# Squares of queries and keys kept in PSUM, one buffer each, and sine and cosine products a tile ahead, in a transformer block on Trainium2

## The chip, the cores and the metric

The kernel runs on one core of a Trainium2 chip. The metric is device time in microseconds (us) of one execution. Before the change three executions took 519.38 us in the median (519.23 to 521.17). All engine times below come from one further execution that the hardware profiler recorded.

## What is computed

The input is a sequence of 2048 tokens with 128 features. A first part (rotary attention with one head of 128, mask, softmax, residual sum and layer norm) is not touched by the change. The second part runs two layers of windowed attention with 8 heads of 64, each followed by a gated feed-forward part. The change lies in the first step of each of the two layers, where queries, keys and values are projected and the lengths of queries and keys are taken:

```python
def l2norm(t):
    return t / jnp.clip(jnp.linalg.norm(t, axis=-1, keepdims=True), 1e-12)

def _layer(x, wqkv, qs, ksc, wo, lg, lb, w1, b1, w2, b2):
    b, n, _ = x.shape
    h = shift_token(x)
    qkv = h @ wqkv
    q, k, v = jnp.split(qkv, 3, axis=-1)
    ...
    q = l2norm(q) * qs
    k = l2norm(k) * ksc
    q, k = rotary_xpos(q, k)
    o = local_attention(q, k, v)
    ...

for l in range(DEPTH):
    x = _layer(x, ...)
```

`rotary_xpos` forms `q * cos * scale + rotate_half(q) * sin * scale`, and the like for `k`.

## The kernel before, in words

The program is written by hand, one instruction stream per engine, with semaphores between them. Every engine takes its own instructions strictly in the order of the program, so an instruction that waits holds everything behind it on that engine. The tokens are cut into 16 tiles of 128 (`TILES`), one tile to the 128 partitions, and a loop over tiles is unrolled (`each_tile`); `u` is the tile's parity and `l` the layer.

**Projection of tile t (16 per layer).** POOL splits the tile's inputs into a high and a low part (`stage`, L430 and L432), two tiles ahead of TensorE. TensorE makes keys, queries and values, in this order, by three matmuls each into three PSUM banks `3u`, `3u+1`, `3u+2` (`project`, L656 to L658), so banks 0 to 5 alternate between even and odd tiles; before it starts tile t it waits until the keys and values of tile t-2 have been read out. ScalarE then does five instructions per tile (`project`, L888 to L903):

- square the keys out of PSUM into an SBUF buffer `sq` (L893),
- copy the queries to SBUF (L895),
- square the queries into `sq` (L897),
- `root`: square roots of both sums of squares (L907). It takes those of this tile's keys and, because the queries' sum is made a tile late, those of the queries of tile t-2,
- copy the values (L902).

VectorE does four instructions per tile (`project`, L1196 to L1201): `sum_k(t)`, the sum of the keys' squares over each head (L1182); `sum_q(t-1)`, the same for the queries of the tile before (L1188); `invert`, the reciprocal of the roots (L1194), which waits for `root`; and `save_k`, which scales the keys out of PSUM into SBUF (L1176) and waits for that reciprocal. `sq` has two halves, by parity, so ScalarE may be one tile further than VectorE's sums:

```python
                    act.wait_ge(s_proj, 3 * T + 1)
                    after(act, s_ssk, T - 1)
                    act_fn(sq[:, u, INNER:2 * INNER], ps[:, 3 * u + 1, :], ACT.Square).then_inc(s_sqk, 1)
```

**Into the attention.** For the rotation VectorE multiplies by the sine (`times_sin`, L1210, two halves per tile) and POOL by the cosine (`front`, L443, one instruction per tile). Those of tiles 0 and 1 are done while the projection still runs: the order on VectorE is written out at L1214 to L1224, the place on POOL is set by the loop index (11 and 13, L457). After the last tile TensorE transposes keys and queries of tile 0 into PSUM (L675, L676), ScalarE copies them out (L914, L919), and the first scores follow (L698). Scores of odd tiles use PSUM banks 5 and 7, and the products with the values use bank 6.

Of the kernel before, what the change touches and what calls it, by code (L numbers as in the profile page):

```python
# [17 lines left out]
TILES = N // P  # L18
# [3 lines left out]
DH = 64  # L22
PAIRS = HEADS // 2
WINDOW = 64
INNER = HEADS * DH
# [3 lines left out]
GROUPS = N // GROUP  # L29
# [10 lines left out]
def build(nc, x, w_qkv1, rope1, w_qkv, q_scale, k_scale, w_o, ln_g, ln_b, w_1, b_1, w_2, b_2, xpos, out):  # L40
# [7 lines left out]
    with ctx:  # L48
# [57 lines left out]
        x_tok = big[:, 5 * 1024:7 * 1024].rearrange("p (t d) -> p t d", d=D)  # L106
        sq = big[:, 5 * 1024:7 * 1024].rearrange("p (u n) -> p u n", u=2)
        tc1, ts0, tc0 = (big[:, 1024 * a:1024 * (a + 1)].rearrange("p (h d) -> p h d", d=DH) for a in (0, 1, 2))
# [215 lines left out]
        def _(pool):  # L324
# [91 lines left out]
            for l in range(DEPTH):  # L416
# [31 lines left out]
                for t in range(TILES):  # L448
                    if t + 2 < TILES:
                        stage(t + 2, t % 2)  # L450
                    if l and t == 1:
                        pool.wait_ge(s_s, 2 * TILES * l)
                        g.memset(kring[:, :, 3, :], 0.0).then_inc(s_kz, 1)
                        pool.wait_ge(s_tab, 64 * (l + 1))
                    if l and 2 <= t < 10:
                        (scale_sin if t % 2 else scale_cos)(l, t // 2 - 1)
                    if t in (11, 13):  # L457
                        front((t - 11) // 2, TILES * l + (t - 11) // 2, (t - 11) // 2)

# [56 lines left out]
        def _(pe):  # L516
# [122 lines left out]
            for l in range(DEPTH):  # L639
# [45 lines left out]
                def scores(t, T, u):  # L685
                    even = kring[:, :, 0:4:3, :] if u == 0 else kring[:, :, 1:3, :]
                    odd = kring[:, :, u:u + 3:2, :]
                    if t == 0:
                        pe.wait_ge(s_vsv, TILES * (l + 1))
                        pe.wait_ge(s_ks, TILES * (l + 1))  # L690
                        after(pe, s_kz, l)
                    after(pe, s_mx, 8 * (T - 1))
                    pe.wait_ge(s_kev, T + 1)
# [143 lines left out]
        def _(act):  # L837
# [49 lines left out]
            for l in range(DEPTH):  # L887
                def project(t, u):  # L888
                    T = TILES * l + t
                    qk = qk_all[:, bass.ds(t, 1), :, :].rearrange("p o h d -> p (o h d)")  # L890
                    act.wait_ge(s_proj, 3 * T + 1)
                    after(act, s_ssk, T - 1)
                    act_fn(sq[:, u, INNER:2 * INNER], ps[:, 3 * u + 1, :], ACT.Square).then_inc(s_sqk, 1)  # L893
                    act.wait_ge(s_proj, 3 * T + 2)
                    act_fn(qk[:, 0:INNER], ps[:, 3 * u, :], ACT.Copy).then_inc(s_qs, 1)  # L895
                    after(act, s_ss, T - 1)
                    act_fn(sq[:, u, 0:INNER], ps[:, 3 * u, :], ACT.Square).then_inc(s_sq, 1)  # L897
                    act.wait_ge(s_ssk, T + 1)
# [149 lines left out]
        def _(dve):  # L1048
# [120 lines left out]
            for l in range(DEPTH):  # L1169
# [9 lines left out]
                def sum_k(t, u):  # L1179
                    T = TILES * l + t  # L1180
                    dve.wait_ge(s_sqk, T + 1)
                    v.tensor_reduce(ss[:, t, 1, :], sq[:, u, INNER:2 * INNER].rearrange("p (h d) -> p h d", d=DH),  # L1182
                                    AX.X, ALU.add).then_inc(s_ssk, 1)

                def sum_q(t, u):
                    T = TILES * l + t
                    dve.wait_ge(s_sq, T + 1)
                    v.tensor_reduce(ss[:, t + 2, 0, :], sq[:, u, 0:INNER].rearrange("p (h d) -> p h d", d=DH),  # L1188
                                    AX.X, ALU.add).then_inc(s_ss, 1)
# [6 lines left out]
                def project(t, u):  # L1196
                    sum_k(t, u)
                    if t:
                        sum_q(t - 1, 1 - u)
                    invert(rn[:, t], t + 1)  # L1200
                    save_k(t, u)  # L1201
# [11 lines left out]

                each_tile(0, TILES - 2, project)  # L1214
                times_sin(0, TILES * l, 0, 0)
                project(TILES - 2, 0)
                times_sin(0, TILES * l, 0, 1)
                project(TILES - 1, 1)
                sum_q(TILES - 1, 1)
                times_sin(1, TILES * l + 1, 1, 0)  # L1220
                invert(rn[:, TILES:TILES + 2, 0], TILES + 1)
# [188 lines left out]
```

## Time and profile before

| what | us |
|---|---|
| median of three executions | 519.38 |
| the profiled execution, its own time | 520.14 |
| its span, first to last instruction | 518.3 |
| TensorE matmul busy | 452.4 (87% of the span) |
| TensorE weight load busy | 362.2 (70%) |
| VectorE busy | 351.6 (68%) |
| ScalarE busy | 357.1 (69%) |
| POOL busy | 264.0 (51%) |
| projection of layer 0, first matmul to first scores | 128.5 to 171.4 |
| projection of layer 1, first matmul to first scores | 315.9 to 356.7 |

The time of an execution is the span and 1.8 us around it. In the rows below PE is TensorE, PEld its weight loads, DVE VectorE, ACT ScalarE and POOL GpSimd; `ps` is PSUM, and `L1182` is a line of the kernel before. A row of the timeline gives the start in us from the first instruction, the duration in us, the engine, the line, the operation, what it writes and reads, how often, and in brackets how long the engine stood idle before it and what ended that. Instructions of one engine overlap a little, so the step from one start to the next is shorter than the duration. The shares of the whole span mix stages with different limits; the projection is read by itself.

### The profile page before, as it was taken

What the parts mean: (1) busy time and instruction counts of PE and PEld (TensorE: products, weight loads), DVE (VectorE), ACT (ScalarE), POOL (GpSimd) and SP (SyncE); (2) the same over time, 40 slices, a digit from 0 to 9 for tenths busy, and PEclk for the clock granted to TensorE, in tenths of its full rate; (3) what the DMA queues carried; (4) which work ended last, traced back from release to release, by engine and by line L of the source; (5) the groups of instructions that cost most, each with busy time, mean ns of one, the idle gap of its engine ahead of it and who ended that gap; (6) DMA issues with size and microseconds to landing.
All of it is one profiled execution on the core that took longest, in us unless ns stands there. A gap on an engine that the chain in (4) does not pass through costs nothing.

```text
span 518.3 us, 12230 instructions
## 1 busy us (share of the span) xinstructions
PE 452.4 (87%) x4284; PEld 362.2 (70%) x4284; DVE 351.6 (68%) x1117; ACT 357.1 (69%) x1000; POOL 264.0 (51%) x247
## 2 busy tenths in 40 slices
PE   6777889997998699999988899995899999997692
PEld 3456778886776588888875676775788888864471
DVE  2676554557799767777765566997677777646356
ACT  2433443342898788888886967997888888869555
POOL 7653340001235376666634376981766666541961
PEclk9989999998899999999999899998999999998997
DMA  7424400000232522222247001333122222310002
GB/s 250 146 67 81 84 1 0 1 2 0 81 123 101 154 74 84 89 87 82 86 116 130 0 1 41 122 123 111 44 83 83 84 84 83 86 41 0 0 1 82
DMA packets 42184, 37.70 MB, mean 73 GB/s; under 512 B 21986, under 2 KB 28428, under 8 KB 42124
## 3 DMA queue, kind: packets, MB, share of 16 engines
q1 hardware_dynamic: 42124, 36.92, 24.4%
q8 instruction: 35, 0.57, 0.5%
q14 instruction: 25, 0.20, 0.1%
HBM read 27.47 MB, written 9.44 MB: 71 GB/s over the span
## 4 chain that ended last, share of the span: by engine, by line
PE 37%; DVE 33%; ACT 10%; issue 6%; POOL 4%; DVEq 0%; ACTq 0%; POOLq 0%
DVE big L1233 8%; PE ps L698 6%; PE ps L730 5%; PE ps L566 4%; DVE ss L1188 3%; DVE qk_all L1176 3%; DVE ss L1182 3%; PE ps L709 3%; DVE nmax L1071 3%; DVE ot L1245 3%; PE ps L586 2%; ACT big L928 2%; DVE big L1210 2%; PE ps L579 2%; PE ps L786 2%
## 5 line engine op out<-in xcount | busy, mean ns | idle before, releaser
L928 ACT ACTIVATE big<-big,smax 128x128 f32<-128x128 f32 x256 | 99.3, 390 | 19.9 <-DVE smax L1233 19.9
L443 POOL TENSOR_TENSOR big<-qk_all,scaled 128x1024 f32<-128x1024 f32 x32 | 77.1, 2408 | 52.9 <-DVE big L1210 34.0
L466 POOL TENSOR_TENSOR big<-big,sinv 128x1024 f32<-128x1024 f32 x32 | 60.7, 1897 | 37.8 <-DVE sinv L1239 37.7
L675 PE MATMUL ps<-ident,big 128*128 128x128 f32 x256 | 64.9, 293 | 8.0 <-DVE big L1210 2.5
L1233 DVE CUSTOM_DVE_ANT_0 big<-ps,mask,qinv 128x128 f32<-128x128 f32 x240 | 67.6, 347 | 4.1 <-PE ps L698 1.1
L675 PEld LDWEIGHTS ps<-ident,big 128*128 128x128 f32 x256 | 37.2, 145 | 16.5 <-issue 10.0
L928 ACT ACTIVATION_READ_ACCUMULATOR big<-big,smax 128x1 f32 x256 | 48.3, 189 | 0.0
L430 POOL CAST hs_hi<-x 128x128 fp32r<-128x128 f32 x16 | 4.7, 292 | 75.4 <-DVE x L1114 55.1
L586 PE MATMUL ps<-qk_all,big 128*128 128x128 f32 x272 | 37.7, 283 | 5.6 <-ACT big L864 2.8
L870 ACT ACTIVATE big<-ps,bias 128x129 f32<-128x129 f32 (+15 forms) x16 | 18.7, 1169 | 34.4 <-DVE bias L1074 34.4
L709 PE MATMUL ps<-ident,big 128*128 128x128 f32 x256 | 38.9, 274 | 3.5 <-POOL big L466 1.8
L586 PEld LDWEIGHTS ps<-qk_all,big 128*128 128x128 f32 x272 | 33.6, 194 | 11.0 <-DVE big L244 4.2
L934 ACT ACTIVATE big<-ps 128x512 f32<-128x512 f32 x64 | 37.7, 589 | 4.3 <-PE ps L709 4.1
L730 PE MATMUL ps<-ot,wo 128*128 128x128 f32 x256 | 35.7, 282 | 4.9 <-DVE ot L1245 4.9
L730 PEld LDWEIGHTS ps<-ot,wo 128*128 128x128 f32 x256 | 31.2, 191 | 12.4 <-issue 12.4
L656 PE MATMUL ps<-wqkv_hi,hs_hi 128*128 128x512 f32 x96 | 39.8, 414 | 0.0
L698 PE MATMUL ps<-kring,qt 64*64 64x128 f32 x1024 | 35.3, 275 | 4.9 <-ACT qt L919 4.9
L658 PE MATMUL ps<-wqkv_hi,hs_lo 128*128 128x512 f32 x96 | 38.8, 404 | 0.0
L657 PE MATMUL ps<-wqkv_lo,hs_hi 128*128 128x512 f32 x96 | 38.7, 403 | 0.0
L1071 DVE TENSOR_REDUCE nmax<-ps 128x1 f32<-128x129 f32 (+15 forms) x16 | 20.6, 1290 | 22.6 <-PE ps L569 18.7
L698 PEld LDWEIGHTS ps<-kring,qt 64*64 64x64 f32 x1024 | 27.7, 132 | 10.6 <-issue 9.0
L486 POOL TENSOR_TENSOR gu_lo<-big,gu_hi 128x512 fp32r<-128x512 f32 (+1 forms) x24 | 30.3, 1288 | 8.7 <-ACT gu_hi L986 8.6
(166 smaller groups left out, 1248.6 us busy)
## 6 DMA issues: line engine op xcount, KB each, us to landing
v_dram<-v_tmp SPq DMA_DIRECT2D x32, 256.0 KB, 2.0
vs<-v_dram SPq DMA_DIRECT2D x32, 256.0 KB, 2.8
vm<-v_dram SPq DMA_DIRECT2D x62, 128.0 KB, 3.1
scaled<-in_xpos SPq DMA_DIRECT2D x8, 512.0 KB, 6.1
qk_all<-in_rope SPq DMA_DIRECT2D x4, 512.0 KB, 8.3
wqkv<-in_w_qkv SPq DMA_DIRECT2D x2, 768.0 KB, 4.5
big<-in_x SPq DMA_DIRECT2D x4, 256.0 KB, 7.1
out<-qk_all SPq DMA_DIRECT2D x4, 256.0 KB, 2.3
```

Source lines behind the costliest of these rows:

```text
L443: g.tensor_tensor(tc[u].rearrange("p (s h) d -> p s h d", s=2), qk_all[:, t].rearrange("p (s h) d -> p s h d", s=2), scaled[:, 0, :, t:t + ...
L466: g.tensor_tensor(pr.rearrange("p (b k) -> p b k", b=8), sc[u].rearrange("p (b k) -> p b k", b=8), sinv[:, :, None].to_broadcast([P, 8, P] ...
L586: ins = mm(ps[:, 6 + i % 2, 0:P], ptb[:, lot % 2, P * a:P * (a + 1)], v1[:, k, :], start=k == 0, stop=k == i)
L656: mm(ps[:, 3 * u + a, :], hs_hi[:, u, :], wqkv_hi[:, part], start=True, stop=False)
L657: mm(ps[:, 3 * u + a, :], hs_hi[:, u, :], wqkv_lo[:, part], start=False, stop=False)
L658: mm(ps[:, 3 * u + a, :], hs_lo[:, u, :], wqkv_hi[:, part], start=False, stop=True).then_inc(s_proj, 1)
L675: mm(ps[:, bank, P * g:P * (g + 1)], cos[:, c:c + P], ident[:], is_transpose=True, start=True, stop=False)
L698: ins = mm(ps[w0:w1, score_bank(u, b), P * g:P * (g + 1)], qt[h0:h1, g, w], keys[h0:h1, g], start=True, stop=True, skip_group_check=True)
L709: ins = tr(ps[:, 4, P * a:P * (a + 1)], pr[:, c:c + P], ident[:])
L730: ins = mm(ps[:, 0, 0:P], wo[:, l, g, :], ot[:, g, :], start=g == 0, stop=g == PAIRS - 1)
L928: act_fn(sc[u][:, P * c:P * (c + 1)], sc[u][:, P * c:P * (c + 1)], ACT.Exp, scale=-1.0, bias=smax[:, u, c:c + 1], accum_out=ssum[:, c:c + ...
L1233: v.tensor_tensor_reduce(sc[u][:, P * c:P * (c + 1)], s, (mask2_first if t == 0 else mask2)[:].rearrange("p a k -> p (a k)"), scale=qinv[: ...
```

## The change

The squares no longer go to SBUF. Keys' squares go to PSUM bank 6 and queries' squares to bank 7, one buffer each for all tiles, and VectorE sums them from there. With one buffer, ScalarE may square tile t only when the sum of tile t-1 is done. VectorE's order within a tile is turned round: the late sum of the queries now stands ahead of the sum of the keys. At the end of each layer's projection the first three of four sine products, and both cosine products on POOL, move one tile ahead. Waits are added for the two banks: ScalarE's first square of a layer waits for what used the banks before, and TensorE's scores of tile 1 wait for the last sum.

```diff
-        sq = big[:, 5 * 1024:7 * 1024].rearrange("p (u n) -> p u n", u=2)
...
-                    if t in (11, 13):
-                        front((t - 11) // 2, TILES * l + (t - 11) // 2, (t - 11) // 2)
+                    if t in (10, 12):
+                        front((t - 10) // 2, TILES * l + (t - 10) // 2, (t - 10) // 2)
...
+                    if t == 1:
+                        pe.wait_ge(s_ss, TILES * (l + 1))
...
+                    if t == 0:
+                        if l:
+                            act.wait_ge(s_xf, 2 * GROUPS * l - 2)
+                        else:
+                            act.wait_ge(s_x0v, GROUPS)
+                            act.wait_ge(s_x0a, GROUPS)
                     act.wait_ge(s_proj, 3 * T + 1)
-                    after(act, s_ssk, T - 1)
-                    act_fn(sq[:, u, INNER:2 * INNER], ps[:, 3 * u + 1, :], ACT.Square).then_inc(s_sqk, 1)
+                    after(act, s_ssk, T)
+                    act_fn(ps[:, 6, :], ps[:, 3 * u + 1, :], ACT.Square).then_inc(s_sqk, 1)
...
-                    after(act, s_ss, T - 1)
-                    act_fn(sq[:, u, 0:INNER], ps[:, 3 * u, :], ACT.Square).then_inc(s_sq, 1)
+                    after(act, s_ss, T)
+                    act_fn(ps[:, 7, :], ps[:, 3 * u, :], ACT.Square).then_inc(s_sq, 1)
...
                 def project(t, u):
-                    sum_k(t, u)
                     if t:
                         sum_q(t - 1, 1 - u)
+                    sum_k(t, u)
                     invert(rn[:, t], t + 1)
                     save_k(t, u)
...
-                each_tile(0, TILES - 2, project)
+                each_tile(0, TILES - 3, project)
                 times_sin(0, TILES * l, 0, 0)
+                project(TILES - 3, 1)
+                times_sin(0, TILES * l, 0, 1)
                 project(TILES - 2, 0)
-                times_sin(0, TILES * l, 0, 1)
+                times_sin(1, TILES * l + 1, 1, 0)
                 project(TILES - 1, 1)
                 sum_q(TILES - 1, 1)
-                times_sin(1, TILES * l + 1, 1, 0)
                 invert(rn[:, TILES:TILES + 2, 0], TILES + 1)
```

In `sum_k` and `sum_q` the operand `sq[...]` becomes `ps[:, 6, :]` and `ps[:, 7, :]`. Line numbers shift: of VectorE's lines L1182, L1188, L1194, L1176, L1210 and L1224 become L1189, L1195, L1201, L1183, L1217 and L1232, and on POOL L430, L432 and L443 become L429, L431 and L442.

VectorE in the middle of the projection, one tile and the start of the next, before (L1176 scales the keys, L1182 and L1188 are the sums of keys and queries, L1194 the reciprocal; `ss` are the sums, `rn` the roots):

```order
L1176 SCALAR_TENSOR_TENSOR qk_all<-rn,ps 128x512
L1182 TENSOR_REDUCE ss<-big 128x8
L1188 TENSOR_REDUCE ss<-big 128x8
L1194 RECIPROCAL rn<-rn 128x16
L1176 SCALAR_TENSOR_TENSOR qk_all<-rn,ps 128x512
```

The same place with the change:

```order
L1183 SCALAR_TENSOR_TENSOR qk_all<-rn,ps 128x512
L1195 TENSOR_REDUCE ss<-ps 128x8
L1189 TENSOR_REDUCE ss<-ps 128x8
L1201 RECIPROCAL rn<-rn 128x16
L1183 SCALAR_TENSOR_TENSOR qk_all<-rn,ps 128x512
```

The sum of the queries (L1195) now stands first, and nothing stands between the sum of the keys (L1189) and the reciprocal (L1201).

VectorE at the end of a layer's projection, from the `save_k` of tile 14 on, before (L1210 are sine products, L1224 the inverse lengths of the queries):

```order
L1176 SCALAR_TENSOR_TENSOR qk_all<-rn,ps 128x512
L1210 TENSOR_TENSOR big<-qk_all,scaled 128x16x32
L1182 TENSOR_REDUCE ss<-big 128x8
L1188 TENSOR_REDUCE ss<-big 128x8
L1194 RECIPROCAL rn<-rn 128x16
L1176 SCALAR_TENSOR_TENSOR qk_all<-rn,ps 128x512
L1188 TENSOR_REDUCE ss<-big 128x8
L1210 TENSOR_TENSOR ts<-qk_all,scaled 128x16x32
L1194 RECIPROCAL rn<-rn 128x2x8
L1210 TENSOR_TENSOR ts<-qk_all,scaled 128x16x32
L1224 TENSOR_SCALAR qinv<-rn 128x128
```

With the change, from the same place on:

```order
L1183 SCALAR_TENSOR_TENSOR qk_all<-rn,ps 128x512
L1217 TENSOR_TENSOR ts<-qk_all,scaled 128x16x32
L1195 TENSOR_REDUCE ss<-ps 128x8
L1189 TENSOR_REDUCE ss<-ps 128x8
L1201 RECIPROCAL rn<-rn 128x16
L1183 SCALAR_TENSOR_TENSOR qk_all<-rn,ps 128x512
L1195 TENSOR_REDUCE ss<-ps 128x8
L1201 RECIPROCAL rn<-rn 128x2x8
L1217 TENSOR_TENSOR ts<-qk_all,scaled 128x16x32
L1232 TENSOR_SCALAR qinv<-rn 128x128
```

The third sine product has moved from behind the last sum to a place ahead of the last `save_k`; the first two, further up, have moved by one tile in the same way. The last reciprocal follows the last sum directly.

## Rows read from the trace of the kernel before

**Rows 1.** Windows: stretch, length, busy PE PEld DVE ACT POOL, clock, DMA, GB/s.

```profile
140.00:150.00 10.00, 10.00 (x43) 7.55 (x43) 9.51 (x19) 10.00 (x25) 3.28 (x9) 1.00 0.34 130
```

**Rows 2.** Chain of waits between 136 and 145 us, shares by line.

```profile
by line: DVE qk_all L1176 38.2%; DVE ss L1182 26.7%; DVE ss L1188 26.4%; DVE rn L1194 7.6%; issue 3.2%; DVEq L1175 0.9%
```

**Rows 3.** Timeline of DVE, one tile in the middle of layer 0's projection.

```profile
137.93 0.69 DVE L1176 SCALAR_TENSOR_TENSOR qk_all<-rn,ps 128x512 f32<-128x512 f32 x1
138.54 0.68 DVE L1182 TENSOR_REDUCE ss<-big 128x8 f32<-128x512 f32 x1
139.13 0.68 DVE L1188 TENSOR_REDUCE ss<-big 128x8 f32<-128x512 f32 x1
139.73 0.24 DVE L1194 RECIPROCAL rn<-rn 128x16 f32<-128x16 f32 x1
140.07 0.69 DVE L1176 SCALAR_TENSOR_TENSOR qk_all<-rn,ps 128x512 f32<-128x512 f32 x1
```

**Rows 4.** Timeline, layer 1's first tile: root, reciprocal that waited for it, scaled keys.

```profile
318.58 0.22 ACT L907 ACTIVATE rn<-ss 128x16 f32<-128x16 f32 x1
...
318.83 0.25 DVE L1194 RECIPROCAL rn<-rn 128x16 f32<-128x16 f32 x1 [0.58 <-ACT rn L907]
...
319.19 0.69 DVE L1176 SCALAR_TENSOR_TENSOR qk_all<-rn,ps 128x512 f32<-128x512 f32 x1
```

**Rows 5.** Timeline of ACT after the first sine product, layer 0.

```profile
164.87 0.22 ACT L907 ACTIVATE rn<-ss 128x16 f32<-128x16 f32 x1 [1.85 <-DVE ss L1182]
164.99 0.58 ACT L902 ACTIVATE v_tmp<-ps 128x512 f32<-128x512 f32 x1
165.47 0.59 ACT L893 ACTIVATE big<-ps 128x512 f32<-128x512 f32 x1
...
166.43 0.61 ACT L897 ACTIVATE big<-ps 128x512 f32<-128x512 f32 x1
167.61 0.22 ACT L907 ACTIVATE rn<-ss 128x16 f32<-128x16 f32 x1 [0.58 <-DVE ss L1182]
```

**Rows 6.** Timeline of POOL and DVE around layer 0's first sine products.

```profile
161.28 2.41 POOL L443 TENSOR_TENSOR big<-qk_all,scaled 128x1024 f32<-128x1024 f32 x1
...
161.53 0.69 DVE L1176 SCALAR_TENSOR_TENSOR qk_all<-rn,ps 128x512 f32<-128x512 f32 x1
162.13 2.11 DVE L1210 TENSOR_TENSOR big<-qk_all,scaled 128x512 f32<-128x512 f32 x1
164.16 0.67 DVE L1182 TENSOR_REDUCE ss<-big 128x8 f32<-128x512 f32 x1
...
166.30 0.68 DVE L1210 TENSOR_TENSOR big<-qk_all,scaled 128x512 f32<-128x512 f32 x1
```

**Rows 7.** Timeline, last scaled keys to first scores, layer 0, then layer 1.

```profile
168.43 0.69 DVE L1176 SCALAR_TENSOR_TENSOR qk_all<-rn,ps 128x512 f32<-128x512 f32 x1
...
170.66 0.60 ACT L919 ACTIVATE qt<-ps 128x512 f32<-128x512 f32 x1 [0.21 <-PE ps L676]
...
171.40 1.10 PE L698 MATMUL ps<-kring,qt 64*64 64x128 f32 x32 [0.78 <-ACT qt L919]
...
354.00 0.69 DVE L1176 SCALAR_TENSOR_TENSOR qk_all<-rn,ps 128x512 f32<-128x512 f32 x1
354.60 0.68 DVE L1188 TENSOR_REDUCE ss<-big 128x8 f32<-128x512 f32 x1
...
356.65 1.10 PE L698 MATMUL ps<-kring,qt 64*64 64x128 f32 x32 [1.96 <-ACT qt L919]
```

**Rows 8.** Groups by line and form: count, busy us, mean ns, idle us before.

```profile
L1182 DVE TENSOR_REDUCE ss<-big 128x8 f32<-128x512 f32 x32 | 21.8, 680 | 1.0 <-ACT big L893 0.9
L1071 DVE TENSOR_REDUCE nmax<-ps 128x1 f32<-128x513 f32 x1 | 0.7, 686 | 0.0
```

**Rows 9.** Timeline, start of layer 0's projection: last copies out of banks, first query copy.

```profile
128.36 1.91 DVE L1114 COPY x<-ps 64x512 f32<-64x512 f32 x3
...
131.46 0.60 ACT L895 ACTIVATE qk_all<-ps 128x512 f32<-128x512 f32 x1 [0.68 <-PE ps L658]
```

More of the change, by code:

```diff
@@ L1181, in sum_k @@
                     dve.wait_ge(s_sqk, T + 1)
-                    v.tensor_reduce(ss[:, t, 1, :], sq[:, u, INNER:2 * INNER].rearrange("p (h d) -> p h d", d=DH),
+                    v.tensor_reduce(ss[:, t, 1, :], ps[:, 6, :].rearrange("p (h d) -> p h d", d=DH),
                                     AX.X, ALU.add).then_inc(s_ssk, 1)
@@ L1187, in sum_q @@
                     dve.wait_ge(s_sq, T + 1)
-                    v.tensor_reduce(ss[:, t + 2, 0, :], sq[:, u, 0:INNER].rearrange("p (h d) -> p h d", d=DH),
+                    v.tensor_reduce(ss[:, t + 2, 0, :], ps[:, 7, :].rearrange("p (h d) -> p h d", d=DH),
                                     AX.X, ALU.add).then_inc(s_ss, 1)
```

## The prediction

> **What bounds the kernel now.** I read the projection by itself, since only it changes: first the busy times of a stretch in its middle, then the chain of waits there, then the timelines. The busy times don't name the limit: in 10 us PE and ACT show 10.00 and DVE 9.51 [rows 1]; all three are nearly full, and PE runs at its full clock (1.00). The chain names it: every step of it is DVE's own, the two sums, the reciprocal and the scaling of the keys [rows 2]. The timeline gives the period of a tile, 140.07 - 137.93 = 2.14 us, as a ring of four starts: scaling to sum of keys 0.61, to sum of queries 0.59, to reciprocal 0.60, to scaling 0.34 [rows 3]. DVE never stands still.
>
> What the reader must see is why it doesn't. The reciprocal needs ACT's root, and the root needs the sum of the keys of the same tile. From the start of that sum to the root are 0.71 us (164.16 in [rows 6] to 164.87 in [rows 5], where ACT had waited), and from the root to a waiting reciprocal 0.25, and on to the scaled keys 0.36 [rows 4]. So a sum of keys at 138.54 makes the reciprocal possible 0.96 later at the earliest, and of that the sum of the queries covers 0.60. In the ring this sum fills the time in which DVE would wait for ACT.
>
> **The change, part by part.**
>
> *Order of the sums.* The sum of the queries goes ahead, and the cover is gone. The ring becomes: scaling to sum of queries 0.61, to sum of keys 0.60, to root 0.71, to reciprocal 0.25, to scaling 0.36, in all 2.53 us, 0.39 more than 2.14. The wait is DVE's own, in order, so the next tile's sums stand behind it; PE waits for the scaled keys two tiles back, and POOL's staging for PE. Tile 0 has no earlier queries, and for tile 1 I charge nothing, since ACT is still late there (its query copy of tile 0 stood 0.68 us idle for PE, [rows 9]); that leaves 14 tiles in each of 2 layers: 28 x 0.39 = **+10.9 us**. Nothing else can hide it: both neighbours of the gap belong to one tile.
>
> *One buffer each.* ACT's square of the keys waits for the sum of the tile before, which the root before it had already waited for: nothing. The square of the queries waits for the sum of the queries, now DVE's first instruction after the scaling. Counted from a root: that sum starts 0.25 + 0.36 + 0.61 = 1.22 later and, at 0.68 long [rows 3], ends at 1.90; ACT itself would be ready for that square at 0.12 + 3 x 0.48 = 1.56 (steps of [rows 5]). So the square starts at about 1.93 and the next root could go at 2.41, still 0.12 ahead of the 2.53 at which DVE releases it. The cost is nothing, with 0.12 us a tile to spare.
>
> *Sums read PSUM.* A reduction over 513 elements of PSUM took 686 ns, one over 512 of SBUF 680 [rows 8]. For the step between two, three copies out of PSUM took 1.91 together [rows 9]; at 0.69 for one the step is 0.61, against 0.59 to 0.60 for the sums now. I take 0.01 more for each of two sums: 28 x 0.02, **+0.6**. From the other side, a PSUM operand behind a wait starts later: the scaling of the keys, which reads PSUM, came 0.11 after the reciprocal's end (318.83 + 0.25 to 319.19, [rows 4]), while the root came 0.04 after the sum's end (164.16 + 0.67 to 164.87). That puts the other end at 0.07 a sum, 28 x 0.14 = +3.9. I take the small value because the copies are nearest: same engine, PSUM source, back to back, as both sums will be. The low end is none, or a gain of 0.01 a sum (0.59 where I counted 0.60).
>
> The Trainium skill, Perfetto Trace Analysis, section Optimizing Scalar/DVE Operations, speaks against this part: it gives VectorE about 125 ns of access overhead per instruction on PSUM and 60 on SBUF. An estimate from that page, 28 x 2 x 0.065 = 3.6 us in place of 0.6, would make the sum 3.0 us higher.
>
> *Squares written to PSUM.* ACT has 2.53 - 2.10 = 0.43 us a tile to spare in the new ring (2.10 is its 0.12 + 4 x 0.48 and a little waiting for PE), so a shorter or slightly longer square moves nothing.
>
> *Sine products.* One more now lies ahead of the last scaled keys. In layer 1 the path after those keys is sum, root, two copies, scores (2.65 us, 354.00 to 356.65 in [rows 7]), and the product taken from behind the sum was not on it. So an unhindered product's step, 0.60 (166.30 to 166.90, the sum's start, 0.08 before the product's end at 0.68 in [rows 6]), is added: 2 x 0.60 = **+1.2**.
>
> *Cosine product against sine product.* The first sine product took 2.11 where another took 0.68: it started at 162.13 inside POOL's cosine product (161.28 to 163.69) and ended 0.55 after that [rows 6]. From the scaling at 161.53 to the next sum were 2.63 us, against 0.61 + 0.60 = 1.21: 1.42 lost. POOL's product began 4.04 us after the scaling two tiles earlier (161.53 - 2 x 2.14 = 157.25), by way of PE and staging. With the new period it starts 4.04 - 5.06 = 1.02 before the scaling that goes ahead of the first sine product, ends 1.39 behind it, and the next sum follows at 1.39 + 0.55 - 0.08 = 1.86: 0.65 lost. The gain is 0.77 in each of two layers, **-1.5**; the ends are no gain and all of 1.42.
>
> *After the last keys.* Layer 0 took 2.97 there (168.43 to 171.40), since the query copy waited for PE's transposes [rows 7]. These now have a tile's time more, so I take layer 1's 2.65: **-0.3**. The last reciprocal moves ahead of the last sine product, with nothing in between; scores don't wait for either.
>
> *Added waits.* ACT's first square in layer 0 waits for the copies that end at 128.36 + 1.91 = 130.27 [rows 9]; it then ends by 130.9, and the query copy behind it is held by PE until 131.46 anyway: nothing, and 0.1 without that cover. In layer 1 it waits for an earlier group of the feed-forward part, done before PE can start: nothing. PE's wait ahead of the scores of tile 1 is for a sum that ends at 355.28 in layer 1, ahead of the scores of tile 0 at 356.65 [rows 7]: nothing. POOL's earlier cosine products delay staging by less than the tile that it is ahead.
>
> **Sum:** 10.9 + 0.6 + 1.2 - 1.5 - 0.3 = +10.9. The profiled execution took 520.14, 0.76 more than the median; it would take 531.0, and the median 519.38 + 10.9 = **530.3 us**, slower by 2.1%.
>
> **Rivals.**
>
> *PSUM reads are dear (chance 0.08).* Each sum costs 0.07 more, the far end above: 3.9 in place of 0.6, 533.6 us. For it speaks the late start of the scaling; against it the step of the copies. The page named above would put it at 533.3.
>
> *ScalarE's single buffer closes the ring (0.03).* A square from PSUM into PSUM is in no row. If its step grew by more than the 0.12 to spare, the root would wait for the square of the queries. At twice 0.48 the loss is 0.36 a tile, 28 x 0.36 = 10 more: 540 us.
>
> *Not slower: ScalarE is the bound, and its squares get shorter (0.05).* ACT shows 10.00 of 10 busy, more than DVE. If its ring sets the period, a square into PSUM that is 0.03 shorter, the spread of its rows for this size (0.58 to 0.61, [rows 5]), gives 2 x 32 x 0.03 = 1.9 us: 517.5 us. It decides only where DVE's ring, wait included, stays under 2.14; that needs sum-to-reciprocal to fall from 0.96 to 0.57, less than the sum itself lasts, and the chain names DVE. ScalarE: Activation LUTs, the Trainium skill, section on what happens when an exp ACTIVATE runs, calls ScalarE's writes to PSUM faster than those to SBUF, which is this rival's direction.
>
> **How the numbers follow.** The forecast has 0.84. Downwards its terms give: the sine product's loss all gone (-1.3), PSUM free (-0.6), each of the ring's five steps 0.01 shorter (28 x 0.05 = -1.4), tile 2 still ScalarE's in both layers (-0.8): 526.2. Upwards: dear PSUM reads (533.6) and part of the cosine overlap staying (up to 1.5). I give **526.5 to 534.5**, which leaves out the two last rivals and the corners. A measurement of this kernel tells about 0.5% (2.6 us) from no change. Slower by more: 0.94; within: 0.04 (the third rival); faster by more: 0.02 (that rival with the cosine loss gone as well).
>
> **What would show it.** In the profile after, scaled keys should start 2.53 us apart; nearly every reciprocal should have some 0.4 us of idle time before it, ended by ACT's root, and the roots should wait for the sum of the keys; the sums should stay at 0.68 to 0.69; the first sine product should take about 1.3; first scores should come 5.3 us after 171.40 (14 x 0.39 + 0.3 + 0.6 - 0.8 - 0.3) and, in layer 1, 10.9 after 356.65. The forecast is wrong if the scaled keys stay within 0.1 us of 2.14, if the reciprocals don't wait, if ACT's idle time lies before the square of the queries, or if the granted clock falls below 1.00 in this stretch.

## The result

| | before | with the change |
|---|---|---|
| median, us | 519.4 (519.23 to 521.17, four executions) | 533.9 (532.4 to 534.86, four executions) |
| ratio | | 1.0269, 95% interval 1.0236 to 1.0301 |
| the profiled execution | 520.14 | 534.01 |
| its span | 518.3 | 532.2 |
| mean granted TensorE clock, share of 2.4 GHz | 0.967 | 0.961 |

The change makes the kernel slower by 14.5 us in the median, 13.9 between the two profiled spans. I had forecast 10.9, a median of 530.3 and a range up to 534.5. In the last comparison below the same two kernels took 520.48 and 533.28: 1.0239 (1.0212 to 1.0266).

### The profile page after: what moved, and what is told of

It reads as the page before. It is cut to its first block, busy times and chain, and to the rows that moved or that the text cites. A ratio compares the mean times of both kernels' runs of the same rounds, so it can differ in the third digit from the quotient of the medians.

```text
span 532.2 us, 12233 instructions
## 1 busy us (share of the span) xinstructions
PE 459.4 (86%) x4284; PEld 363.1 (68%) x4284; DVE 352.8 (66%) x1117; ACT 361.4 (68%) x1000; POOL 265.1 (50%) x247
## 4 chain that ended last, share of the span: by engine, by line
PE 45%; DVE 25%; ACT 10%; issue 6%; POOL 4%; DVEq 0%; ACTq 0%; POOLq 0%
DVE big L1241 8%; PE ps L699 6%; PE ps L731 5%; PE ps L655 4%; PE ps L565 4%; PE ps L710 3%; DVE qk_all L1183 3%; PE ps L657 3%; PE ps L656 3%; DVE nmax L1078 3%; DVE ot L1253 3%; PE ps L585 2%; PE ps L787 2%; PE ps L578 2%; PE ps L789 2%
## 5 line engine op out<-in xcount | busy, mean ns | idle before, releaser
L442 POOL TENSOR_TENSOR big<-qk_all,scaled 128x1024 f32<-128x1024 f32 x32 | 77.0, 2406 | 59.1 <-DVE big L1217 40.0
L429 POOL CAST hs_hi<-x 128x128 fp32r<-128x128 f32 x16 | 5.1, 320 | 76.2 <-DVE x L1121 53.8
L699 PE MATMUL ps<-kring,qt 64*64 64x128 f32 x1024 | 36.4, 281 | 7.7 <-ACT qt L926 7.7
```

The costliest lines, as they stand in the source:

```text
L442: g.tensor_tensor(tc[u].rearrange("p (s h) d -> p s h d", s=2), qk_all[:, t].rearrange("p (s h) d -> p s h d", s=2), scaled[:, 0, :, t:t + ...
L699: ins = mm(ps[w0:w1, score_bank(u, b), P * g:P * (g + 1)], qt[h0:h1, g, w], keys[h0:h1, g], start=True, stop=True, skip_group_check=True)
```

## The profile after

The timeline of VectorE, one tile in the middle of layer 0's projection (it answers to [rows 3]; L1183 scales the keys, L1195 and L1189 are the sums of queries and keys, L1201 the reciprocal):

```profile
138.39 0.69 DVE L1183 SCALAR_TENSOR_TENSOR qk_all<-rn,ps 128x512 f32<-128x512 f32 x1
139.00 0.68 DVE L1195 TENSOR_REDUCE ss<-ps 128x8 f32<-128x512 f32 x1
139.60 0.68 DVE L1189 TENSOR_REDUCE ss<-ps 128x8 f32<-128x512 f32 x1
140.56 0.25 DVE L1201 RECIPROCAL rn<-rn 128x16 f32<-128x16 f32 x1 [0.28 <-ACT rn L914]
140.92 0.69 DVE L1183 SCALAR_TENSOR_TENSOR qk_all<-rn,ps 128x512 f32<-128x512 f32 x1
```

The period is 140.92 - 138.39 = 2.53 us where [rows 3] had 2.14. The steps between starts are 0.61, 0.60, 0.96 and 0.36. The 0.96 from the sum of the keys to the reciprocal is the trip to ScalarE and back, and nothing covers it now: the reciprocal stands idle for 0.28 us, ended by ScalarE's root.

ScalarE over the same tile (L904 squares the queries, L914 is the root, L909 copies the values, L900 squares the keys, L902 copies the queries):

```profile
139.71 0.58 ACT L904 ACTIVATE ps<-ps 128x512 f32<-128x512 f32 x1 [0.23 <-DVE ss L1195]
140.31 0.22 ACT L914 ACTIVATE rn<-ss 128x16 f32<-128x16 f32 x1
140.43 0.58 ACT L909 ACTIVATE v_tmp<-ps 128x512 f32<-128x512 f32 x1
140.91 0.59 ACT L900 ACTIVATE ps<-ps 128x512 f32<-128x512 f32 x1
141.43 0.59 ACT L902 ACTIVATE qk_all<-ps 128x512 f32<-128x512 f32 x1
```

The root goes 0.71 after the start of the sum of the keys (139.60 to 140.31), the same 0.71 as in [rows 5, 6]. ScalarE's idle time, 0.23 a tile, lies before the square of the queries, which waits for its single buffer.

The groups of VectorE between 130 and 178 us (count | busy us, mean ns | idle us before, by whom), and from the waits of the same stretch (total us, times, longest):

```profile
L1195 DVE TENSOR_REDUCE ss<-ps 128x8 f32<-128x512 f32 x16 | 10.9, 683 | 0.0
L1189 DVE TENSOR_REDUCE ss<-ps 128x8 f32<-128x512 f32 x16 | 10.9, 681 | 0.6 <-ACT ps L900 0.6
L1201 DVE RECIPROCAL rn<-rn 128x16 f32<-128x16 f32 x17 | 4.3, 253 | 5.8 <-ACT rn L914 5.8
```

```profile
ACT ps L904 <- DVE ss L1195: 5.6, 14, 1.4
PE ps L655 <- DVE qk_all L1183: 3.3, 11, 1.4
```

The sums last 683 and 681 ns from PSUM; from SBUF the sum of the keys lasted 680 [rows 8]. TensorE, which never waited in [rows 1], now waits for the scaled keys.

The first sine product, and the first scores of layer 0 and of layer 1 (they answer to [rows 6, 7]):

```profile
164.26 1.29 DVE L1217 TENSOR_TENSOR big<-qk_all,scaled 128x512 f32<-128x512 f32 x1
165.48 0.68 DVE L1195 TENSOR_REDUCE ss<-ps 128x8 f32<-128x512 f32 x1
```

```profile
176.31 1.28 PE L699 MATMUL ps<-kring,qt 64*64 64x128 f32 x32 [3.05 <-ACT qt L926]
...
369.10 1.98 PE L699 MATMUL ps<-kring,qt 64*64 64x128 f32 x32 [3.06 <-ACT qt L926]
```

The first scores are 4.91 us later than in [rows 7] in layer 0, and 12.45 later in layer 1, where I had 5.3 and 10.9. Layer 1's thirty-two score matmuls took 1.98 us instead of 1.10.

To find the time, I cut each profiled span at VectorE's first and last scaled keys and TensorE's first scores. All cuts are starts in the timelines; the last column runs to the end of the span. The kernels below the second row are the experiments.

| kernel | first scaled keys | to last, layer 0 | to first scores | to first scaled keys, layer 1 | to last, layer 1 | to the end |
|---|---|---|---|---|---|---|
| before | 133.05 | 35.38 | 2.97 | 147.79 | 34.81 | 164.30 |
| the change | 133.17 | 40.48 | 2.66 | 149.79 | 40.34 | 165.76 |
| swap_sbuf | 135.12 | 39.66 | 2.65 | 148.19 | 39.61 | 164.77 |
| psum_keys_first | 132.51 | 47.52 | 2.66 | 149.93 | 47.21 | 165.27 |
| keys_psum_two | 132.63 | 35.32 | 2.94 | 147.81 | 34.80 | 164.70 |
| cos_ahead | 134.86 | 33.88 | 2.65 | 149.94 | 33.45 | 164.72 |
| after_fill | 132.97 | 40.88 | 2.65 | 147.81 | 40.33 | 164.56 |
| after_products_back | 132.75 | 39.84 | 2.66 | 148.06 | 39.75 | 164.74 |
| after_again | 135.54 | 40.34 | 2.65 | 149.84 | 40.31 | 165.42 |
| after_timed | 132.15 | 40.57 | 2.65 | 149.79 | 40.35 | 165.79 |
| after_ffn_fill | 134.82 | 40.34 | 2.66 | 148.24 | 40.32 | 164.32 |
| cos_ffn_fill | 132.22 | 33.89 | 2.65 | 148.45 | 33.45 | 165.94 |
| sin_cos_ahead | 134.08 | 35.65 | 2.65 | 147.79 | 35.42 | 165.91 |
| cos_fill | 134.06 | 33.54 | 2.78 | 149.12 | 33.93 | 164.77 |

The two projections cost 5.10 + 5.53 us, the stretch behind the last keys of layer 0 gives 0.31 back: +10.3. The other +3.5 lies where the change edits nothing: 2.00 between the first scores of layer 0 and layer 1's projection, and 1.46 behind the last keys of layer 1. Of the 2.00, 1.58 are one place in the feed-forward part: from the start of its second group of matmuls to the first matmul behind the group are 5.82 us (298.85 to 304.67), and 4.24 in the kernel before (293.53 to 297.77). TensorE there, with the change (a matmul of 128x512 steps 0.23 at 2.4 GHz and 0.43 at 1.2):

```profile
295.57 0.40 PE L789 MATMUL ps<-hn_hi,w_lo 128*85 128x512 f32 x1
298.85 0.47 PE L787 MATMUL ps<-hn_hi,w_hi 128*128 128x512 f32 x1 [2.89 <-DVE big L1323]
...
299.62 0.39 PE L787 MATMUL ps<-hn_hi,w_hi 128*128 128x512 f32 x1
299.85 0.52 PE L788 MATMUL ps<-hn_lo,w_hi 128*128 128x512 f32 x1
300.17 0.63 PE L789 MATMUL ps<-hn_hi,w_lo 128*128 128x512 f32 x1
300.60 0.63 PE L787 MATMUL ps<-hn_hi,w_hi 128*128 128x512 f32 x1
...
304.67 0.40 PE L787 MATMUL ps<-gu_hi,w_hi 128*128 128x512 f32 x1
```

The windows of the change: this place, and the projection's middle (busy PE PEld DVE ACT POOL, clock, DMA, GB/s):

```profile
300.00:303.20 3.20, 3.20 (x10) 2.35 (x9) 1.31 (x2) 2.76 (x5) 3.20 (x4) 0.50 0.00 0
133.00:164.00 31.00, 29.22 (x117) 20.73 (x115) 26.08 (x50) 28.13 (x62) 13.31 (x28) 1.00 0.27 102
```

And TensorE in the kernel before:

```profile
289.19 0.63 PE L788 MATMUL ps<-hn_hi,w_lo 128*128 128x512 f32 x1
...
293.53 0.47 PE L786 MATMUL ps<-hn_hi,w_hi 128*128 128x512 f32 x1 [1.63 <-DVE big L1315]
293.84 0.40 PE L787 MATMUL ps<-hn_lo,w_hi 128*128 128x512 f32 x1
...
297.77 0.40 PE L786 MATMUL ps<-gu_hi,w_hi 128*128 128x512 f32 x1
```

Both kernels have a stretch at 1.2 GHz here. In the kernel before it lies on the first group of matmuls (0.63 at 289.19), and TensorE then stands idle for VectorE anyway (1.63): it costs nothing. With the change the first group runs at full clock, the idle time grows to 2.89, and the second group, on which the path then runs, has half the clock. In the projection itself the granted clock is 1.00.

## The experiments

Times of a comparison are those of the same chip: before took 521.38 us (519.52 to 522.33) beside the first four, 521.24 (518.97 to 522.31) beside the second four, and 520.48 (519.14 to 522.8) beside the last.

**swap_sbuf: the order of the sums alone.** The kernel before with one edit:

```diff
-                    sum_k(t, u)
                     if t:
                         sum_q(t - 1, 1 - u)
+                    sum_k(t, u)
```

> Only VectorE's order within a tile is changed in the kernel before: the late sum of the queries ahead of the sum of the keys; squares stay in SBUF with two halves, products stay where they were. Theory (the order bares the root's latency): scaled keys 2.53 us apart as with the whole change, every reciprocal with some 0.28 us of idle time ended by ACT's root; 28 to 29 tiles x 0.39 = 11 us, less 1.5 for the first sine product's wait, so about 529 us, and up to 3 more if the granted clock falls in as many places as with the whole change. Rival (PSUM traffic or the single buffer causes the loss): the period stays at 2.14 and the time at 519 to 520.

Measured 531.69 us (529.55 to 532.58), ratio 1.0196 (1.0169 to 1.0222).

```profile
145.22 0.69 DVE L1176 SCALAR_TENSOR_TENSOR qk_all<-rn,ps 128x512 f32<-128x512 f32 x1
145.83 0.68 DVE L1188 TENSOR_REDUCE ss<-big 128x8 f32<-128x512 f32 x1
146.42 0.68 DVE L1182 TENSOR_REDUCE ss<-big 128x8 f32<-128x512 f32 x1
147.38 0.25 DVE L1194 RECIPROCAL rn<-rn 128x16 f32<-128x16 f32 x1 [0.28 <-ACT rn L907]
147.74 0.69 DVE L1176 SCALAR_TENSOR_TENSOR qk_all<-rn,ps 128x512 f32<-128x512 f32 x1
```

This timeline of VectorE shows the same ring with squares in SBUF: 2.52 us, the same 0.96, the same 0.28 of idle time. The order makes the loss in the projection; PSUM isn't needed for it. Against the change's 1.0269 the third product and the clock behind the projections are missing here (148.19 and 164.77 in the table).

**psum_keys_first: single buffers in PSUM, old order.** The changed kernel with the edit above the other way round.

> The changed kernel with VectorE's old order (sum of the keys first), squares in PSUM with one buffer each. Theory: the single buffer now binds. The square of the queries waits for the sum that stands second, and the root behind it: sum to sum 0.60, sum 0.68, 0.04, square to root 0.60, root to reciprocal 0.25, to scaling 0.36, to next sum 0.60, a period of 3.13 in place of 2.53; 29 x 0.60 = 17 us more, about 551 us. Rival (the order alone makes the loss and the buffers cost nothing): period back to 2.14, about 520 us.

Measured 548.0 us (546.94 to 549.25), ratio 1.0522 (1.0495 to 1.055). Its VectorE, and its ScalarE below:

```profile
144.94 0.69 DVE L1183 SCALAR_TENSOR_TENSOR qk_all<-rn,ps 128x512 f32<-128x512 f32 x1
...
146.17 0.68 DVE L1195 TENSOR_REDUCE ss<-ps 128x8 f32<-128x512 f32 x1
147.61 0.25 DVE L1201 RECIPROCAL rn<-rn 128x16 f32<-128x16 f32 x1 [0.77 <-ACT rn L914]
147.97 0.69 DVE L1183 SCALAR_TENSOR_TENSOR qk_all<-rn,ps 128x512 f32<-128x512 f32 x1
```

```profile
146.88 0.58 ACT L904 ACTIVATE ps<-ps 128x512 f32<-128x512 f32 x1 [0.84 <-DVE ss L1195]
147.37 0.21 ACT L914 ACTIVATE rn<-ss 128x16 f32<-128x16 f32 x1
```

The period is 3.03, a little under the 3.13 of the theory: the square of the queries waits for the sum of the queries, and the root stands behind that square, in order. So with one buffer for the queries' squares the old order is the worse one, and the buffer is what makes the new order the better choice. The rows also give what no row of before had: from a square written to PSUM to the next instruction are 0.49 us (146.88 to 147.37), nearly the 0.48 of a square of the queries into SBUF (149.50 to 149.98 in the kernel before).

**keys_psum_two: the keys' squares in PSUM, two buffers, old order.** The kernel before with banks 6 and 7 by parity for the keys' squares, and the change's waits at the ends:

```diff
-                    act_fn(sq[:, u, INNER:2 * INNER], ps[:, 3 * u + 1, :], ACT.Square)
+                    act_fn(ps[:, 6 + u, :], ps[:, 3 * u + 1, :], ACT.Square)
...
-                    v.tensor_reduce(ss[:, t, 1, :], sq[:, u, INNER:2 * INNER].rearrange(...
+                    v.tensor_reduce(ss[:, t, 1, :], ps[:, 6 + u, :].rearrange(...
```

> The kernel before with only the keys' squares in PSUM, in banks 6 and 7 by parity (two buffers); queries' squares, order and products as before. Theory (reads and writes of PSUM cost nothing here): period 2.14 us, time within 1 us of 519.4. Rival (a sum out of PSUM costs 0.07 more): 32 x 0.07 = 2.2 us more, 521.6 us, and the step between the two sums 0.66 in place of 0.59.

Measured 520.8 us (519.43 to 522.48), ratio 0.9995 (0.9979 to 1.001).

```profile
139.60 0.69 DVE L1184 SCALAR_TENSOR_TENSOR qk_all<-rn,ps 128x512 f32<-128x512 f32 x1
140.21 0.68 DVE L1190 TENSOR_REDUCE ss<-ps 128x8 f32<-128x512 f32 x1
140.81 0.67 DVE L1196 TENSOR_REDUCE ss<-big 128x8 f32<-128x512 f32 x1
141.40 0.24 DVE L1202 RECIPROCAL rn<-rn 128x16 f32<-128x16 f32 x1
141.75 0.69 DVE L1184 SCALAR_TENSOR_TENSOR qk_all<-rn,ps 128x512 f32<-128x512 f32 x1
```

One sum reads PSUM, the other SBUF, side by side: steps of 0.60 and 0.59, period 2.15 in this tile. Both projections are as long as before (35.32 and 34.80). Neither the square's way into PSUM nor the sum's way out costs anything that can be measured.

**cos_ahead: POOL's cosine products alone, a tile earlier.** The kernel before with the change's edit on `front` (10, 12 for 11, 13).

> The kernel before with only POOL's two cosine products one tile ahead (loop indices 10 and 12); the sine products stay. Theory (the first sine product waits for POOL's product): POOL's second product then ends ahead of the first sine product, which takes 0.68 in place of 2.11; 1.4 us saved in each of two layers, 516.6 us, changed by up to 1.5 either way where the granted clock falls at other places. Rival (the 2.11 us are the product's own, whatever POOL does): 2.11 stays and the time is 519.4 us.

Measured 521.26 us (518.89 to 522.67), ratio 0.9994 (0.9979 to 1.001). POOL's second cosine product and VectorE's first sine product:

```profile
160.82 2.41 POOL L443 TENSOR_TENSOR big<-qk_all,scaled 128x1024 f32<-128x1024 f32 x1
```

```profile
163.81 0.74 DVE L1210 TENSOR_TENSOR big<-qk_all,scaled 128x512 f32<-128x512 f32 x1
164.47 0.67 DVE L1182 TENSOR_REDUCE ss<-big 128x8 f32<-128x512 f32 x1
```

The cosine product ends at 163.23, ahead of the sine product, which takes 0.74 instead of 2.11, and both projections are shorter, by 1.50 and 1.36 us. The total doesn't move. In this profile 2.15 come back between the projections, 1.55 of them in the second group of layer 0's feed-forward part (5.79 us from 294.13 to 299.92), as with the change. This kernel has neither the change's squares in PSUM nor its waits, so these don't make that loss.

**after_products_back: the change without its products.** Sine and cosine products at their old places.

> The changed kernel with its sine and cosine products at the places that they have in the kernel before; the order of the sums and the two single buffers in PSUM stay. Theory, by the prediction's terms: the third sine product goes back behind the last sum, which takes its step of 0.60 off the path in each layer (-1.2 us); the first sine product still runs beside POOL's cosine product, and since that is a matter of the period and not of the tile, it still takes about 1.3 us, as in the changed kernel. So 533.9 - 1.2 = 532.7. Rival 1: moving the cosine products a tile ahead is what shortened the first sine product from 2.11 to 1.3; then it takes about 2.1 here, and the two effects cancel: 533.9 + 2 x 0.8 - 1.2 = 534.3. Rival 2: what comes after the last keys waits for something else, and nothing moves: 533.9.

Measured 530.03 us (529.23 to 534.46), ratio 1.0204 (1.0168 to 1.0239). The first sine product:

```profile
166.31 1.32 DVE L1217 TENSOR_TENSOR big<-qk_all,scaled 128x512 f32<-128x512 f32 x1
167.55 0.68 DVE L1195 TENSOR_REDUCE ss<-ps 128x8 f32<-128x512 f32 x1
```

1.32 at the old place: the shorter sine product comes with the longer period, not with the move. Rival 1 of this run is out. The projections are 0.64 and 0.59 shorter than with the change, the third product's step of 0.60 in each. By the ratios the time fell by 3.4 us against the first comparison of the change and by 1.8 against the last, more than these 1.2, though the intervals overlap. In the profile the low clock lies on the first group, as in the kernel before (148.06). Its six executions fall into two groups, four of 529.2 to 530.1 us at a mean granted clock of 0.968 and two of 534.5 at 0.959.

**sin_cos_ahead: all four products, nothing else.** The kernel before with the change's order of the products.

> The kernel before with the change's order of both sine and cosine products and nothing else: old order of the sums, squares in SBUF. Theory: period 2.14 us; the first sine product stands beside POOL's cosine product as before and takes about 2.1; the third product now lies ahead of the last scaled keys, 0.6 us in each layer, so the projection is 1.2 us longer in the two layers together; on top of that the low clock may fall on the feed-forward part (1.6 us), as it did in the changed kernel and with the cosine products alone. 521.3 + 1.2 = 522.5, or 524 with it. Rival: the prediction's sum for the products (+1.2 - 1.5 - 0.3), which takes back more than it costs: 520.7 or less.

Measured 521.16 us (520.13 to 524.62), ratio 1.0014 (0.9993 to 1.0036).

```profile
160.70 2.10 DVE L1210 TENSOR_TENSOR big<-qk_all,scaled 128x512 f32<-128x512 f32 x1
162.72 0.68 DVE L1182 TENSOR_REDUCE ss<-big 128x8 f32<-128x512 f32 x1
```

At the old period the first sine product takes 2.10, as the theory said, and the projections are 0.27 and 0.61 longer. The total lies between theory and rival and can't be told from no change.

**after_fill: TensorE kept busy ahead of the first scores.** The change with nine more matmuls in each layer; nothing reads what they write:

```diff
+                    if t == -1:
+                        for n in range(9):
+                            mm(ps[:, 2, :], hs_hi[:, 0, :], wqkv_hi[:, 0:INNER], start=True, stop=True)
```

> The changed kernel with nine more matmuls of 128x512 on TensorE in each layer, between the transposes of tile 0's queries and its first scores, where TensorE otherwise stands idle for ScalarE's copy; they write a bank of PSUM (2) that the next matmul into it overwrites, and nothing reads them. Theory: of the +13.9 us of the changed kernel some 10.6 are the order of the sums and the products, and part of the rest (0.4 in layer 0, 1.1 in layer 1) is TensorE's granted clock, which falls after the idle stretch behind the last keys (0.69 in 178 to 182 us, 0.53 in 368 to 372 us). With TensorE kept busy there the clock stays at 1.00 through the first scores and the transposes of tile 1, and the median falls by 1 to 1.5 us, from 533.9 to about 532.6. The projection's period stays at 2.53. Rival: the rest has nothing to do with TensorE's idle time there; the matmuls then gain nothing, or cost up to 1 us where they last longer than the idle time: 533.9 to 535.

Measured 534.19 us (529.87 to 536.11), ratio 1.0245 (1.0208 to 1.0281): by the median no gain. In the profile, the second shortest of the six at 530.97, both stretches behind the projections are 2.0 and 1.2 shorter than with the change, and the second scores come 7.05 us after the last keys instead of 8.05. The executions scatter too much for a verdict.

**after_again and after_timed: the change once more.**

> The changed kernel once more, for a second profile. Theory: the shift of 1.6 us inside the feed-forward part of layer 0 (granted clock 0.79 in 301 to 306 us of the first profile) comes with where the clock falls and need not recur; the projection's part of the loss (scaled keys 2.53 us apart, first scores of layer 0 some 4.9 us later than in the kernel before) recurs to 0.1 us. Rival: the feed-forward part is slower by the change itself (its banks or its waits), and the 1.6 us recur at the same place.

> The changed kernel unchanged, timed on the same chip as the three others of this call, so that they can be held against it. Theory: ratio 1.027 as before; between the first scores of layer 0 and the first scaled keys of layer 1 the profile shows 149.8 us as in the two profiles of the changed kernel so far (147.8 in the kernel before), because the stretch of some 3.4 us in which TensorE is granted half its clock falls on the feed-forward part's second group of matmuls. Rival: that place is chance; then this stretch is 148.1 here.

One execution of the first took 535.86 us; the second 533.28 (532.98 to 533.94). Three profiles now agree: 149.79, 149.84 and 149.79 between the projections, though their first scaled keys start at 133.17, 135.54 and 132.15. The loss in the feed-forward part comes with this kernel again and again; it is no accident of one execution. (The clock of 0.79 in the first of these expectations is that of 298 to 306 us; 301 to 306 have 0.76.)

**after_ffn_fill: TensorE kept busy between the two groups.** The change, and behind the first group of `up`:

```diff
+                    if l == 0 and j == 0:
+                        for n in range(11):
+                            mm(ps[:, down_bank(0), :], w1_hi[:, 0:P], hn_hi[:, 0:GROUP], start=True, stop=True)
```

> The changed kernel with eleven more matmuls of 128x512 on TensorE in layer 0, between the feed-forward part's first and second group, where TensorE stood idle for 2.89 us and then ran its second group at half clock; they write a bank that the next part overwrites, and nothing reads them. Theory: the idle time there is what the fall of the clock follows, so with TensorE busy the second group runs at full clock, and the stretch from layer 0's first scores to layer 1's first scaled keys falls from 149.8 to 148.2 us: some 1.5 us of the changed kernel's loss, 0.3% of the median. Rival: the clock falls at this place whatever TensorE does there; the stretch stays at 149.8, or grows by up to 0.5 where the added matmuls last longer than the idle time or run at half clock themselves.

Measured 531.18 us (530.09 to 532.49), ratio 1.0196 (1.017 to 1.0222), against 1.0239 for the change beside it. TensorE at the place (L803 are the added matmuls):

```profile
297.33 2.74 PE L803 MATMUL ps<-hn_hi,w_hi 128*128 128x512 f32 x11
300.39 0.47 PE L787 MATMUL ps<-hn_hi,w_hi 128*128 128x512 f32 x1 [0.32 <-DVE big L1326]
...
301.62 0.40 PE L789 MATMUL ps<-hn_hi,w_lo 128*128 128x512 f32 x1
301.85 0.39 PE L787 MATMUL ps<-hn_hi,w_hi 128*128 128x512 f32 x1
```

The second group runs at full clock, and the stretch is 148.24: the 1.55 are gone, by nothing but work that nobody uses. Behind layer 1's last keys another 1.47 are gone (164.32) in this profile, though nothing was edited there; that loss isn't fixed to the change either. In all 2.1 us of the median (533.28 to 531.18).

**cos_fill and cos_ffn_fill: can the kernel before gain?** cos_ahead with the added matmuls of after_fill, and with those of after_ffn_fill.

> The kernel before with two edits of its own: POOL's cosine products one tile ahead (which alone shortened the first sine product from 2.11 to 0.74 us in each layer and yet gave a ratio of 0.9994), and nine more matmuls on TensorE in its idle time ahead of the first scores of each layer, whose output nothing reads. Theory: the 2 x 1.4 us that the cosine products gave back were lost again to TensorE's granted clock at the start of the attention (0.72 in 170 to 174 us and 0.86 in 174 to 178 us of that run, where the kernel before had 0.97 and 1.00); with TensorE kept busy the clock holds, and the time is 2 to 2.8 us below the kernel before: ratio 0.995. Rival: the gain was lost elsewhere (a chain that does not run through the projection's end); ratio 1.000, or up to 1.003 by the matmuls' own time.

> The kernel before with POOL's cosine products one tile ahead, and the same eleven matmuls in layer 0's feed-forward part. Theory: the cosine products alone take 1.5 us off the projection in layer 0 and 1.4 in layer 1; what took them back was half clock in the feed-forward part (1.6 us) and after the first scores (0.6 and 0.5). Without the first of these the time is 1.5 to 2 us below the kernel before: ratio 0.9965. Rival: the low clock falls on another place of the path in its stead, as it did with the matmuls ahead of the first scores: ratio 0.999 to 1.001.

The first took 519.73 us (518.68 to 523.24), ratio 0.9991 (0.997 to 1.0012): the 0.995 of the theory was missed. In its profile the projections are 1.84 and 0.88 shorter than before, and 1.33 come back between them. There the low clock of the feed-forward part lies on the first group, where it costs nothing; the loss is in the first tiles of layer 0's attention, where the granted clock is 0.69 from 178 to 182 us and was 1.00 before. The second took 519.32 (517.11 to 521.48), ratio 0.9976 (0.9956 to 0.9996). This is faster than both kernels of this study, by a little. Its profile has no low clock in layer 0's feed-forward part, but 1.64 more than before behind layer 1's last keys: part of the gain moved on to the next place.

## Why the prediction was right in sign, and 3 to 4 us short

**The order of the sums: right.** The trip to ScalarE and back, laid bare, makes the period 2.53, and swap_sbuf shows that it takes no more than the order. My reciprocal was to wait some 0.4 us; it waits 0.28, since the sum of the keys itself fills the first 0.68 of the 0.96. The period was worked out from starts and doesn't hang on that.

**Single buffers: nothing, as said, but a sign was set wrong.** The square of the queries starts 0.23 late and could hand on at 139.71 + 0.49 = 140.20; the sum of the keys lets the root go at 140.31. Of the 0.12 to spare 0.11 are left. I had listed idle time of ScalarE before that square as a sign against the forecast, while my own sum (ready at 1.56, started at 1.93) required it. psum_keys_first shows what lies behind the spare: with the other order this buffer does close the ring, and the period is 3.03.

**Sums from PSUM: +0.6 forecast, at most 0.3 measured.** keys_psum_two has steps of 0.60 and 0.59 side by side and a ratio of 0.9995. swap_sbuf and after_products_back have the same order of the sums and their products at the same places, and differ in where the squares lie: by 0.18 and 0.14 us in the two projections, some 0.01 a tile. The rival of dear PSUM reads falls, and its time of 533.6 was met for another reason. Perfetto Trace Analysis, the Trainium skill, section Optimizing Scalar/DVE Operations, gives VectorE about twice the access overhead on PSUM that it has on SBUF; these rows don't show it for a reduction of 128x512 between its neighbours.

**ScalarE as the bound: no.** The period followed VectorE's ring, to 2.53 and to 3.03, and ScalarE stands idle for 0.23 us a tile. The remark of the Trainium skill that this rival leans on (ScalarE: Activation LUTs) is in the section Step-by-step: what each stage is for; the steps behind a square, 0.49 us into PSUM and 0.48 into SBUF, show no gain from it.

**Products: right. The last keys: right in size, by luck.** The third product's step was forecast at 0.60 a layer and is 0.64 and 0.59 (after_products_back); the first sine product was to take about 1.3 and took 1.29. Behind the last keys of layer 0 are 2.66 for a forecast 2.65, but the reason that I gave isn't the one that the runs show. I let the transposes come in time because they have a tile more. In the kernel before they ran at 1.2 GHz, 0.42 us each, behind 2.54 us of idle time (one microsecond in their middle, where the granted clock is 0.50):

```profile
167.40:168.40 1.00, 1.00 (x6) 1.00 (x6) 0.93 (x3) 0.70 (x2) 0.00 (x0) 0.50 0.00 0
```

cos_ahead and swap_sbuf leave the sine products where they were, have these transposes at full clock, 0.27 each, and 2.65 too; keys_psum_two has the low clock there again, and 2.94. So the 0.3 came back with the clock, without a tile's time more.

**What the sum lacked.** With no term for PSUM my terms give 10.9 + 1.2 - 1.5 - 0.3 = 10.3, and the projections with the stretch behind them took 10.3 more. The step that failed is one that I put at nothing without a reason: I let everything behind the first scores move along unchanged. The rest of the kernel isn't rigid. TensorE falls to 1.2 GHz behind some of its idle stretches, and which of them decides whether that costs: on the first group of the feed-forward part it is hidden, on the second it costs 1.58. after_ffn_fill shows this cause by taking it away. TensorE: Matmul & The Clock Gate, the Trainium skill, section on HAM oscillation, describes such a fall behind a wait, in each turn of a loop, where the next turn then starts at the low clock. The rows agree that the fall comes behind idle time, 2.89 us here, but not that the work starts at the low clock: the group's first four matmuls still ran at 2.4 GHz, and the clock fell about 1 us after they began (298.85 to 299.85). For the 0.4 at the start of layer 0's attention and the 1.46 behind layer 1's last keys the granted clock in the rows (scores of 1.98 for 1.10) speaks for the same cause, but no run isolates them; sin_cos_ahead and cos_ffn_fill lose as much behind layer 1's last keys (165.91 and 165.94). That 533.9 still lies inside my range is luck: the upper end stood for dear PSUM reads and a cosine overlap that stays, and neither came.

**Left open.** What picks the idle stretch behind which the clock falls. The kernels without moved products all kept 147.8 to 148.2 between the projections; of those with them cos_ahead and psum_keys_first lost 2.1 as the change did, sin_cos_ahead and after_fill nothing, and cos_fill 1.33 at another place. So the products alone don't decide it.

## What to carry to other kernels

On an engine that takes its work in order, look at what lies between an instruction and the other engine's answer that it feeds: an independent instruction there is the cover, and moving it a place up lays the round trip bare, in every tile. A second buffer is worth what order it permits: the new order takes 2.53 with one buffer and 2.52 with two, the old one 3.03 with one and 2.14 with two. And a saving of 1 or 2 us in one stage of a kernel like this is judged by cutting the span stage by stage, since the later stages can give back as much by where TensorE's clock falls.

## What the hardware showed unasked

An edit that shortened both projections by 2.9 us in all left the median where it was (cos_ahead): in its profile 1.55 of them come back at one place at 1.2 GHz that the edit doesn't touch. And eleven useless matmuls took 2.1 us off a kernel (after_ffn_fill), by keeping another such place at 2.4 GHz. Even ahead of every edit the profiles differ by more than most effects here: the first scaled keys of the one changed kernel start at 132.15, 133.17 and 135.54.
